# Query and key strips copied from SBUF to SBUF, without tables in DRAM between

### Which function is being tuned?

```python
def _L0_xattn_ref(q, k, v):                 # b, d, m = 32, 64, 256; h = 8 heads
    qh = q.reshape(b * h, d // h, m)
    kh = k.reshape(b * h, d // h, -1)
    vh = v.reshape(b * h, c // h, -1)
    qk = jnp.einsum('bdm,bdn->bmn', qh, kh) * scale
    sm = jax.nn.softmax(qk, axis=-1)
    return jnp.einsum('bmn,bcn->bcm', sm, vh).reshape(b, c, m)
...
x = x + jnp.tanh(g_xattn[0]) * _L0_xattn_ref(_layernorm(x), ctx_2048, ctx_2048)
x = x + jnp.tanh(g_ffn[0]) * _L0_ffn_ref(_layernorm(x), router_weight, gate_up_proj, down_proj)
```

### What was edited?

The two scratch tables and the DMAs that fill them are left out. Four DMAs for Q and four for K copy the split parts straight from SBUF to SBUF: each takes one part, 128 partitions of 1 KB, and fills 8 partitions with 16 KB each. They are issued where the loads from the tables were, and the writers of the parts wait for these copies instead of the writes to the tables. Bytes into Q and K stay the same, 512 KB each per tile.

```diff
-        q_scr = nc.dram_tensor("q_scr", [PW, PARTS, HR, HPT * D], F32, kind="Internal").ap()
-        k_scr = nc.dram_tensor("k_scr", [PW, PARTS, HR, HPT * D], F32, kind="Internal").ap()
...
-            def part_write(T, d, scr, parts, out_sem, ready, per_tile):
-
-                s = T.slot(d)
-                hold(sp, SP_H, ready, T.count(d, per_tile, per_tile))
-                sp.dma_start(scr[s].rearrange("a c (n d) -> a (c n) d", d=D).rearrange("a p d -> p a d"),
-                             parts[:, s].bitcast(F32)).then_inc(out_sem[s], 16)
...
+            def strips(T, d, to, parts, order, ready, landed):
+
+
+                s = T.slot(d)
+                hold(sp, SP_H, st_done, T.count(d - 2, HPT, 0))
+                hold(sp, SP_H, ready, T.count(d, 4 if ready is ln1 else 1, 4 if ready is ln1 else 1))
+                for n, a in enumerate(order):
+                    sp.dma_start(to[HR * n:HR * n + HR, s].bitcast(F32).rearrange("p n d -> p (n d)"),
+                                 parts[:, s, a].bitcast(F32)).then_inc(landed[s], 16)
+
             def q_read(T, d):
-
-                s = T.slot(d)
                 rows_zeroed(T, d, q_zero)
-                hold(sp, SP_H, st_done, T.count(d - 2, HPT, 0))
-                hold(sp, SP_H, q_out[s], T.slot_count(d, 16))
-                for n in range(2):
-                    sp.dma_start(Q[16 * n:16 * n + 16, s].bitcast(F32).rearrange("p n d -> p (n d)"),
-                                 q_scr[s].rearrange("a c m -> (a c) m")).then_inc(q_in[s], 16)
+                strips(T, d, Q, QS, (0, 1, 0, 1), ln1, q_in)
 
             def k_read(T, d):
-
-                s = T.slot(d)
                 rows_zeroed(T, d, k_zero)
-                hold(sp, SP_H, st_done, T.count(d - 2, HPT, 0))
-                hold(sp, SP_H, k_out[s], T.slot_count(d, 16))
-                rows = k_scr[s].rearrange("a c m -> (a c) m")
-                for to, of, n in ((0, 0, 16), (16, 8, 8), (24, 0, 8)):
-                    sp.dma_start(K[to:to + n, s].bitcast(F32).rearrange("p n d -> p (n d)"), rows[of:of + n, :]
-                                 ).then_inc(k_in[s], 16)
+                strips(T, d, K, KS, (0, 1, 1, 0), k_low, k_in)
...
-                    part_write(T, 2, k_scr, KS, k_out, k_low, 1)
...
-                if ahead(T):
-                    part_write(T, 2, q_scr, QS, q_out, ln1, 4)
...
                 if T.has(d - PW):
-                    need(pool, k_out[s], T.slot_count(d - PW, 16))
+                    need(pool, k_in[s], T.slot_count(d - PW, 64))
```

### What does the profiler show before the change?

One profiled execution on the slowest core, in us unless ns is written; L12 is line 12 of the kernel. 1 busy time (PEld: TensorE's weight loads), 2 busy tenths in 40 slices (PEclk: granted clock), 3 DMA queues, 4 the chain that ended last, 5 costly groups with the idle time before them and its releaser, 6 DMA issues.

```text
span 1019.6 us, 14488 instructions
## 1 busy us (share of the span) xinstructions
PE 597.6 (59%) x3940; PEld 477.5 (47%) x3940; DVE 444.0 (44%) x888; ACT 421.3 (41%) x922; POOL 517.6 (51%) x483
## 2 busy tenths in 40 slices
PE   0335436564555567676665229787887777877600
PEld 0234324443434445454443128675777676767500
DVE  4443324234335455544442416444444454545228
ACT  3023224242334444444444016565666565656400
POOL 6110121052344433334445736888888888888830
PEclk9986767667667777877777559899889999899755
DMA  6996898897888888889784664889999899989577
GB/s 153 128 260 154 201 199 150 212 192 144 229 159 185 177 156 184 184 194 199 186 177 144 245 190 97 193 192 207 191 211 202 198 201 200 207 193 202 78 173 267
DMA packets 119238, 188.90 MB, mean 185 GB/s; under 512 B 19074, under 2 KB 92482, under 8 KB 118114
## 3 DMA queue, kind: packets, MB, share of 16 engines
q1 hardware_dynamic: 81522, 117.88, 49.5%
q0 software_dynamic: 35504, 68.49, 32.7%
q10 hardware_dynamic: 2176, 2.10, 0.6%
HBM read 89.69 MB, written 98.09 MB: 184 GB/s over the span
## 4 chain that ended last, share of the span: by engine, by line
DMA 46%; issue 19%; PE 12%; SPq 6%; ACT 6%; POOL 5%; DVE 4%; POOLq 1%; ACTq 0%; DVEq 0%
DMA sums<-PE_T,XE 17%; DMA Q<-MXT 8%; DMA o_scr<-O 8%; DMA SM<-o_scr 4%; POOL sums L662 4%; PE ST L1196 2%; PE OX L1212 2%; ACT PE_T L1107 2%; DMA r_scr<-SM 2%; DVE ACC L957 2%; PE SC L1183 2%; DMA q_scr<-QS 2%; PE SC L1305 2%; DMA SHARED<-r_scr 2%; SPq L393 2%
## 5 line engine op out<-in xcount | busy, mean ns | idle before, releaser
L662 POOL DMA_INDIRECT sums<-PE_T,XE x192 | 302.6, 1576 | 79.2 <-issue 38.4
L1031 ACT ACTIVATE PE_T<-ST 128x512 f32<-128x512 f32 x256 | 139.8, 600 | 285.7 <-PE ST L1196 239.8
L1196 PE MATMUL ST<-Q,K 98*128 98x256 f32 x512 | 117.7, 354 | 177.5 <-DMA Q<-MXT 162.1
L1196 PEld LDWEIGHTS ST<-Q,K 98*128 98x128 f32 x512 | 92.8, 243 | 194.7 <-issue 96.8
L727 DVE TENSOR_REDUCE MX<-SC 128x4 f32<-128x1024 f32 x128 | 153.8, 1219 | 67.7 <-PE SC L1183 66.1
L1183 PE MATMUL SC<-K,Q 96*128 96x256 f32 x512 | 113.4, 355 | 65.4 <-DMA Q<-q_scr 43.5
L614 POOL DMA_INDIRECT x_rows<-XN,IDX x128 | 125.8, 983 | 44.4 <-issue 37.8
L1305 PE MATMUL SC<-XTP,WP 128*128 128x320 f32 x768 | 136.9, 332 | 0.0
L1183 PEld LDWEIGHTS SC<-K,Q 96*128 96x128 f32 x512 | 89.8, 244 | 97.1 <-issue 85.9
L1305 PEld LDWEIGHTS SC<-XTP,WP 128*128 128x128 f32 x768 | 128.1, 211 | 0.2
L1317 PE MATMUL ST<-WP,HP 128*128 128x256 f32 x384 | 70.6, 326 | 74.4 <-ACT PE_T L1107 67.6
(11 more groups left out here) (123 smaller groups left out, 692.5 us busy)
## 6 DMA issues: line engine op xcount, KB each, us to landing
x_rows<-FILL POOLq DMA_DIRECT2D x40, 642.0 KB, 11.4
W<-experts_dram SPq DMA_DIRECT2D x64, 384.0 KB
XE<-x_rows SPq DMA_DIRECT2D x64, 321.0 KB
sums<-ZERO SPq DMA_DIRECT2D x36, 256.0 KB, 2.9
Q<-q_scr SPq DMA_DIRECT2D x34, 256.0 KB, 12.3
o_scr<-O SPq DMA_DIRECT2D x16, 512.0 KB
ACC<-sums SPq DMA_DIRECT2D x32, 256.0 KB, 6.6
XE<-x_rows SPq DMA_DIRECT2D x64, 80.2 KB
```

The costliest lines, as they stand in the source:

```text
L662: pool.indirect_dma_start(sums_dram[(n * NJ + j) % NS], bass.IndirectOffsetOnAxis(ap=XE[0:m, n, j, ROW - 1:ROW].bitcast(I32), axis=0), Y[0 ...
L1031: nc.scalar.activation(PE_T[:, h % EXP_RING, :], ST[:, h % 2, :], ACT.Exp, scale=SCALE).then_inc(exp_done, 1)
L1196: mm = nc.tensor.matmul(ST[:, bank, r * D:(r + 1) * D], K[:, s1, n, r * P:(r + 1) * P], Q[:, s1, n, :], start=True, stop=True)
```

### How long did it take before?

| | |
|---|---|
| median of 3 runs | 1021.18 us (1017.89 to 1027.08) |
| profiled execution | 1021.49 us, span 1019.6 us |
| TensorE busy (matmul) | 597.6 us, 59% |
| GpSimd, VectorE, ScalarE busy | 517.6, 444.0, 421.3 us |
| mean granted TensorE clock | 0.782 |
| DMA | 188.90 MB, 185 GB/s |
| chain that ended last | DMA 46%, issue 19%, PE 12% |

### What did the forecast say?

The prediction took the strips' transfer, limited by the few partitions filled, to bound each attention turn: 8 us more, less 2 to 3 us for removed writes, is 5 us over 16 or 17 turns, some 80 us; 1098 us, range 990 to 1150.

### What happened to the run time?

Run time went up by 4.9%.

The changed kernel takes 1072.6 us (median of 10 runs, 1059.9 to 1076.0) against 1018.8 us before (10 runs), 54 us slower; the ratio is 1.049 with a 95% interval of 1.0447 to 1.0533. All ratios here come from the runs in the faster of two states, so this one is not quite the quotient of the two medians, which is 1.053. The forecast was 1098 us, 990 to 1150.

A forecast was written before the change was run, and what follows sets the result against it.

The forecast's parts named there:

- two rows of maxima: Attention stage: TensorE waits 151.0 us, in 16 waits, for this copy into Q, issued behind the strip loads on SyncE's queue.
- its rival: Strips: slow 16 KB DRAM rows limit, not few partitions; 5 us less per turn, 940 to 960 us; faster by over 1%: 0.22.
- the strips: Loads filling Q and K per turn: eight DMAs at 2.6 us take 21 us, about 8 us more per turn.
- the 13 us: Strip loads before the change: five DMAs bring 1 MB from about 310.8 to 324, or 2.6 us each.
- the writes taken away: Two 256 KB writes per turn, ahead of small copies from and to attention scratch tables; removal gives back 2 to 3 us.
- the net of 5 us per turn: Attention stage: about 8 us more for strips, less 2 to 3 us for removed writes, leaves 5 us per turn.
- 16 or 17 turns: Attention stage: the turns in each of which the 5 us was counted, some 80 us in all.
- The experts' stage: Stage of the experts: the change was to add nothing there.

### Why was the prediction right, and what it mis-sized?

**The cause.** The change is slower because it fills Q and K by eight DMAs of eight adjacent partitions, where three of the five before filled sixteen. With that cut alone, tables and DRAM loads kept, the kernel before became 5.8% slower by the ratio of the runs (1090.3 us on a chip where it took 1032.1); the change makes it 4.9% slower (1072.6 against 1018.8, ratio 1.049). With the eight partitions of each DMA four apart, and nothing else different, the changed kernel took 939.8 us on that chip, 8.9% faster than before.

**Where the turn ends.** The prediction said that TensorE's turn ends with two rows of maxima that are copied into Q, and that the copy stands behind the strip loads in SyncE's queue. That held: TensorE's waits for this copy rose from 163 us (151.0, and 11.9 more at the same place that the view puts down to "issue") to 209.0 us, and the stretch from the first strip's issue to TensorE's next start rose from 16.16 to 21.05 us, the means over the loop's nine turns.

**Adjacent partitions, not slow packets.** The prediction read the loads as limited by the few partitions that each fills, and its rival blamed the 16 KB reads out of DRAM. The runs settle it against the rival: the same DRAM loads, put on every second partition, landed in 6.4 us and not in 11.5, and that kernel took 957.3 us, ratio 0.929. But they also show that the number of partitions is not the limit by itself, as the sum of the prediction had it: the changed kernel fills eight per DMA either way, and was slow only with the eight side by side. During the strips the DMA engines showed 50 to 93 GB/s with adjacent partitions and 163 to 201 GB/s with spread ones, at the same half of their busy time. The Trainium skill, "SBUF — State Buffer", section "Door 1", gives each DMA port of SBUF two blocks of four adjacent partitions; by that rule eight adjacent partitions have two ports and eight that are four apart have eight, and both traces agree. The Trainium skill, "DMA: Bandwidth & Descriptors", section "Why a DMA increments its semaphore by 16 and not by 1", has a DMA run on the largest number of engines, up to 16, that divides the slowest dimension of both its sides. For 128 rows read and eight written that is eight, and the half-busy slices agree with it; that half was not the limit here.

**Mis-sized: the strips.** Eight DMAs at 2.6 us each, 21 us in place of 13 and so 8 us more per turn, was too much; it was 4.9 us, the mean over the loop. The 21 us came out, as the time until the maxima land and TensorE starts (21.05); but the same stretch before was 16.16 us, and the 13 us ended with the last strip. The 2.6 us came from dividing all of the 13 us by five, though part of such a stretch doesn't grow with the number of DMAs, as the end of the zero fills ahead in the queue and the landing of the last bytes. An estimate from 16.16 us with five and 21.05 us with eight gives 1.6 us for each DMA and some 8 us fixed.

**Mis-sized: the writes taken away.** Leaving out the writes to the tables was to give back 2 to 3 us per turn, and was worth at most about 1 us: put back, with nothing reading them, they took the ratio from 1.049 to 1.054, with intervals that overlap, and the loop's turn from 32.8 to 33.8 us, where the kernel before took 1.3% longer. Why they cost so little was not tried.

**The sum.** The strips were priced some 3 us too high and the removed writes some 2 us too high, and the two errors offset each other. So it is partly luck that the net of 5 us per turn was close to the measured 4.6 us in the loop (28.2 to 32.8). It was then counted for 16 or 17 turns, though the five turns ahead of the loop grew by 1.7 us only (37.3 to 39.0). Hence 54 us slower and not 80. Why those five grew less wasn't tried; GpSimd's queue fills a table of tokens at the same time, and TensorE's granted clock there is the same as before (0.70). The experts' stage was left alone, as foretold: from the last strip load to the end 515.6 us against 513.1.

**What was good in the change.** With spread partitions on both sides, the copies within SBUF take 939.8 us and the way over DRAM tables 957.3 us, on the same chip. Those 17 us are not shown to be the worth of leaving out the tables alone: the two also differ in how the rows are spread, every fourth partition against every second, and no run parts the two. The adjacent partitions cost more than that.

### What carries over to other kernels?

Count the partitions that one DMA fills, and how they lie, before its bytes: here a DMA that turned a tile's partitions into eight adjacent rows was slow for those rows, and neither a shorter way nor fewer bytes helped. Where the order of rows is free, as in the sum of a matmul, try them four apart; in the changed kernel that cost nothing and was worth 13% (0.911 against 1.049). And read such a cost as a fixed part and a part per DMA, from two cases, before multiplying it.

### What was not expected of the hardware?

The spread eight-row DMAs held 163 to 201 GB/s in 1 KB pieces with half of the engine time busy, as much as the mean of the kernel before on all engines (185 GB/s). A DMA that reads 128 partitions and fills eight took SyncE 0.65 to 0.69 us to issue, against 0.35 to 0.39 us in the kernel before for one that loads 16 KB rows from DRAM into adjacent partitions; with the 16 rows on every second partition that load took 0.58 us (two in 1.16 us). In the changed kernel this is 3.6 us more per turn until the maxima are issued (328.02 - 321.54 against 313.76 - 310.83), and it did not show in the time: with eight-row loads from the tables, which issue in half the time, the kernel was no faster than the changed kernel with its writes put back (1090.3 and 1087.0 us on the same chip). With the partitions spread, the issuing may be what sets the rate: 128 KB per 0.65 to 0.69 us is 190 to 202 GB/s, an estimate, and the spread strips held about that. No run tried it.
